# Storing every second block of converted expert weights in quarters, and the output stores after a common wait

## The diff under test

Blocks of slot 0 (every even one) are converted and stored as before. Blocks of slot 1 go through a second buffer of 512 columns, `castb1`, in 4 pieces (W1) or 2 pieces (W2): each piece is cast, stored, and the next cast writes the same 512 columns again. All stores still wait for the store before them (`serialize=True`). At the end of the kernel each output store waits for the last instruction of VectorE, ScalarE, TensorE and GpSimd; before, it waited for the last write of its own chunk of `xTs`. The identity that transposes the bias is loaded as 8 x 8 in place of 128 x 128.

```diff
-        castb = sb("castb", [128, 2048], BF16)
+        castb = sb("castb", [128, 2560], BF16)
...
-            pb.fence(exempt=("stg0", "stg1", "castb0"))
+            pb.fence(exempt=("stg0", "stg1", "castb0", "castb1"))
...
-                        pb.op("gpsimd", lambda e, slot=slot: e.tensor_copy(
-                            castb[:, 0:2048],
-                            stg[:, slot * 2048:(slot + 1) * 2048]),
-                            reads=[f"stg{slot}"], writes=["castb0"])
-                        pb.dma("gpsimd", sw1_d[ex, fg, :, half * 2048:(half + 1) * 2048],
-                               castb[:, 0:2048],
-                               "ppw", reads=["castb0"], serialize=True)
+                        if slot == 0:
+                            pb.op("gpsimd", lambda e: e.tensor_copy(
+                                castb[:, 0:2048], stg[:, 0:2048]),
+                                reads=["stg0"], writes=["castb0"])
+                            pb.dma("gpsimd",
+                                   sw1_d[ex, fg, :, half * 2048:(half + 1) * 2048],
+                                   castb[:, 0:2048],
+                                   "ppw", reads=["castb0"], serialize=True)
+                        else:
+                            for qr in range(4):
+                                pb.op("gpsimd", lambda e, qr=qr: e.tensor_copy(
+                                    castb[:, 2048:2560],
+                                    stg[:, 2048 + qr * 512:2048 + (qr + 1) * 512]),
+                                    reads=["stg1"], writes=["castb1"])
+                                pb.dma("gpsimd",
+                                       sw1_d[ex, fg, :,
+                                             half * 2048 + qr * 512:
+                                             half * 2048 + (qr + 1) * 512],
+                                       castb[:, 2048:2560],
+                                       "ppw", reads=["castb1"], serialize=True)
...
+                            for qr in range(2):
+                                pb.op("gpsimd", lambda e, qr=qr: e.tensor_copy(
+                                    castb[:, 2048:2560],
+                                    stg[:, 2048 + qr * 512:2048 + (qr + 1) * 512]),
+                                    reads=["stg1"], writes=["castb1"])
+                                pb.dma("gpsimd",
+                                       sw2_d[ex, dc, :,
+                                             qt * 1024 + qr * 512:
+                                             qt * 1024 + (qr + 1) * 512],
+                                       castb[:, 2048:2560],
+                                       "ppw", reads=["castb1"], serialize=True)
...
-            idf32x = lsb("idf32x", [128, 128], F32)
+            idf32x = lsb("idf32x", [8, 8], F32)
...
-            pb.dma("sync", idf32x[:, :], idf32_d[:, :], "dmisc", writes=["idf32x"])
+            pb.dma("sync", idf32x[:, :], idf32_d[0:8, 0:8], "dmisc", writes=["idf32x"])
...
+        final_waits = [("dv", pb.cnt["dv"]), ("sc", pb.cnt["sc"]),
+                       ("pe", pb.cnt["pe"]), ("gp", pb.cnt["gp"])]
         for dc in range(DCH):
-            pb.dma("gpsimd", out_t[dc], xch(dc), "dst", reads=[f"x{dc}"])
+            pb.dma("gpsimd", out_t[dc], xch(dc), "dst",
+                   reads=[f"x{dc}"], wait=final_waits)
```

More of the change, by code:

```diff
@@ L715, in emit_moe0 @@
                                writes=[f"stg{slot}"])
[L716 to L722, removed]
+                        if slot == 0:
+                            pb.op("gpsimd", lambda e: e.tensor_copy(
+                                castb[:, 0:1024], stg[:, 0:1024]),
+                                reads=["stg0"], writes=["castb0"])
+                            pb.dma("gpsimd",
+                                   sw2_d[ex, dc, :, qt * 1024:(qt + 1) * 1024],
+                                   castb[:, 0:1024],
+                                   "ppw", reads=["castb0"], serialize=True)
+                        else:
+                            for qr in range(2):
[3 more added lines that the diff above has]
+                                    reads=["stg1"], writes=["castb1"])
+                                pb.dma("gpsimd",
+                                       sw2_d[ex, dc, :,
[3 more added lines that the diff above has]
+                                       "ppw", reads=["castb1"], serialize=True)
                 pb._dep_update((), [f"pp{ex}"], ("ppw", pb.cnt["ppw"]))
```

## The computation

```python
# x: (8, 2048, 1024) f32; D = 1024, FF = 4096, 8 experts, top 2
xn = _layernorm(x)
x = x + attn0(xn) + moe0(xn)          # layer 0
xn = _layernorm(x)
x = x + attn1(xn) + ternary_ffn(xn)   # layer 1: causal attention with 4 KV heads

def moe0(h):
    g = softmax(h @ Wr)                                   # (S, 8)
    top2_w, top2_idx = top_k(g, 2); top2_w /= sum(top2_w)
    hid = relu(einsum('bsh,ehf->bsef', h, W1))            # every expert
    expert_out = einsum('bsef,efh->bseh', hid, W2)
    return sum(take(expert_out, top2_idx) * top2_w)
```

## Where the time went without the edit

| what | value |
|---|---|
| time of the kernel before, median of 2 runs | 7131.78 us (6988.42 and 7275.14) |
| the profiled execution's own time | 6985.92 us |
| its span (slowest core; all cores 6959.2 to 6984.1) | 6984.1 us |
| TensorE matmul busy | 5322.2 us (76%) |
| GpSimd busy | 1060.0 us (15%) |
| experts, TensorE busy in 3200 to 3600 us / DMA busy share | 368.96 us of 400 / 0.74 |
| experts, TensorE busy in 4350 to 4750 us / DMA busy share | 394.46 us of 400 / 0.41 |
| TensorE idle for W1 and W2 blocks from scratch, 1633 to 3960 us | 71.1 and 72.8 us |
| the same, 3960 to 5340 us | none listed |
| eight output stores of 1 MB: issued | from 6880.70 to 6977.38 us, about 13.8 us apart |
| output store, issue to landing (median) | 4.1 us |
| GpSimd, from the end of a cast to the issue of its store | 0.54 us |

### Its profile

One profiled execution on the slowest core, in us unless ns is written; L12 is line 12 of the kernel. 1 busy time (PEld: TensorE's weight loads), 2 busy tenths in 40 slices (PEclk: granted clock), 3 DMA queues, 4 the chain that ended last, 5 costly groups with the idle time before them and its releaser, 6 DMA issues.

```text
span 6984.1 us, 83071 instructions; the slowest of 8 cores (6959.2 to 6984.1 us)
## 1 busy us (share of the span) xinstructions
PE 5322.2 (76%) x22930; PEld 2146.4 (31%) x23303; DVE 1440.8 (21%) x2660; ACT 1924.7 (28%) x2813; POOL 1060.0 (15%) x1169
## 2 busy tenths in 40 slices
PE   3566666646989999999989999999999435555546
PEld 0222222212434434434434444444444111111112
DVE  5222222222001010100101010101010543333336
ACT  0355555541111111111111112121211025554531
POOL 0233333332222222222222100000000000000000
PEclk9888777877999999999999999999999566776768
DMA  1534334346777777777777544434444000000012
GB/s 62 162 113 137 124 122 141 109 162 173 233 231 224 231 243 226 236 246 224 229 243 227 192 148 159 148 145 146 150 151 151 18 22 3 3 7 3 4 41 81
DMA packets 205108, 989.73 MB, mean 142 GB/s; under 512 B 23014, under 2 KB 33518, under 8 KB 137082
## 3 DMA queue, kind: packets, MB, share of 16 engines
q1 hardware_dynamic: 92922, 573.29, 24.0%
q0 software_dynamic: 111744, 411.09, 19.6%
HBM read 841.69 MB, written 142.61 MB: 141 GB/s over the span
## 4 chain that ended last, share of the span: by engine, by line
PE 59%; DMA 12%; ACT 11%; DVE 11%; issue 6%; DVEq 0%; ACTq 0%; SPq 0%; POOL 0%; POOLq 0%
PE bankA L747 21%; PE bankA L768 21%; ACT exp L360 7%; DMA w2buf<-sw 5%; DMA w1buf<-sw 5%; PE bankB L350 5%; PE bankA L338 2%; PE bank L493 2%; ACT rtmpB L919 1%; PE bankA L1124 1%; PE bankA L1225 1%; DVE rhl L450 1%; DVE rb L460 1%; DVE rb L1075 1%; DVE xnTs L292 1%
## 5 line engine op out<-in xcount | busy, mean ns | idle before, releaser
L768 PE MATMUL bankA<-hid,w2buf 128*128 128x512 bf16 x8028 | 1788.1, 381 | 110.7 <-DMA w2buf<-sw 72.8
L747 PE MATMUL bankA<-xnTs,w1buf 128*128 128x512 bf16 x8027 | 1796.6, 382 | 81.1 <-DMA w1buf<-sw 71.1
L755 ACT ACTIVATE hid<-bankA 128x512 bf16<-128x512 f32 x1024 | 611.3, 597 | 3144.7 <-PE bankA L747 3144.7
L768 PEld LDWEIGHTS bankA<-hid,w2buf 128*128 128x128 bf16 x8192 | 797.8, 98 | 1101.0 <-issue 166.4
L747 PEld LDWEIGHTS bankA<-xnTs,w1buf 128*128 128x128 bf16 x8192 | 799.8, 98 | 1087.3 <-issue 157.2
L360 ACT ACTIVATE exp<-bankA,colpool 128x1024 bf16<-128x1024 f32 x832 | 907.5, 1113 | 498.0 <-PE bankA L338 468.2
L776 DVE TENSOR_TENSOR mtmp<-bankA,cbs 128x512 f32<-128x512 f32 x256 | 177.1, 692 | 3398.7 <-PE bankA L768 3398.7
L716 POOL CAST castb<-stg 128x1024 bf16<-128x1024 f32 x256 | 268.3, 1048 | 1457.1 <-DMA stg<-l0w 1457.1
L699 POOL CAST castb<-stg 128x2048 bf16<-128x2048 f32 x128 | 245.7, 1919 | 1004.9 <-DMA stg<-l0w 1004.9
L110 POOL DMA_DIRECT2D stg<-l0w x384 | 332.1, 865 | 221.3 <-DVE wkbf L310 203.2
L350 PE MATMUL bankB<-exp,vG 128*65 128x512 bf16 x640 | 260.8, 471 | 130.8 <-DVE exp L371 74.5
(11 more groups left out here) (218 smaller groups left out, 3230.7 us busy)
## 6 DMA issues: line engine op xcount, KB each, us to landing
w1buf<-sw SPq DMA_DIRECT2D x256, 1024.0 KB, 6.8
w2buf<-sw SPq DMA_DIRECT2D x256, 1024.0 KB, 6.8
stg<-l0w POOLq DMA_DIRECT2D x128, 1024.0 KB, 7.5
stg<-l0w POOLq DMA_DIRECT2D x256, 512.0 KB, 5.9
sw<-castb POOLq DMA_DIRECT2D x128, 512.0 KB, 3.1
sw<-castb POOLq DMA_DIRECT2D x256, 256.0 KB, 3.4
xTs<-xT SPq DMA_DIRECT2D x8, 1024.0 KB, 17.3
wtf<-l1wt SPq DMA_DIRECT2D x16, 512.0 KB
```

What stands on the lines that cost most here:

```text
L747: e.matmul(bnk[:, :], w1buf[:, slot * 4096 + dc * NT + fp * 128: slot * 4096 + dc * NT + (fp + 1) * 128], xnch(dc)[:, t0:t0 + NT], start=( ...
L755: pb.op("scalar", lambda e, f=f, bnk=bnk: e.activation(hid[:, f * NT:(f + 1) * NT], bnk[:, :], AF.Relu), reads=[bkkey], writes=[f"hid{f % ...
L768: e.matmul(bnk[:, :], w2buf[:, slot * 4096 + fc * 128:slot * 4096 + (fc + 1) * 128], hid[:, fc * NT:(fc + 1) * NT], start=(fc == 0), stop= ...
```

## A guess before measuring

TensorE sets the time until the conversion stream overspends its 930 us slack: experts end 180 to 210 us later, less some eased weight waits, plus 27 us for output stores, giving 7190 us, from 7030 to 7360 us.

## Measured

The edit cost 3.0% of the run time.

The changed kernel is slower: its time is 1.0305 times that of the kernel before, 95% interval 1.022 to 1.039. The median over all 11 executions is 7366.55 us (7190.32 to 7605.41), and 7175.58 us over 10 executions before.

A forecast was written before the change was run, and what follows sets the result against it.

The forecast's parts named there:

- its mechanism: In the conversion stream, every piece but the last waits for its store to land, spending more than some 930 us to spare.
- the last expert's turn: On TensorE, the last expert starts near 4880 us, with experts from 1633.3 us taking about 465 us each.
- the base of the sum: The time before the change to which the loss is added: 6986 us, the profiled execution before.
- Conversion per expert: In the stream: about 520 us in attention, 700 us beside the experts, perhaps 670 us as eased DMA load shortens loads.
- The landing of a 128 KB store: Per piece in the stream: an estimated 2.4 us in attention and 4.0 us beside the experts.
- The slack: Time by which the conversion stream runs ahead of the last expert's start: some 930 us.
- The last expert's weights: End of the stream: ready near 5170 us, or 5110 us since it speeds up while TensorE stands still.
- the forecast delay: At the experts' end: near 5550 us in place of 5340 us, 180 to 210 us later.
- Less waiting for weights: On TensorE in the experts: some weight waits ease, taking an unstated amount off the 180 to 210 us.
- The tail: After the last addition: eight output stores of 4.1 us each, 33 us where 6.7 us stood, 27 us more.
- The way to no slowdown: Pieces land under 3 us, conversions take under 600 us, only the tail remains: 7015 us; within 2% had chance 0.35.
- The smaller identity: The identity that transposes the bias, loaded as 8 x 8: saves next to nothing.

## Looking back

### Why the prediction was right in its mechanism and where its numbers failed

**The main cause.** The changed kernel is 3% slower because every second block of converted weights is stored in pieces, each of which must land before the next is cast and stored. This makes 320 waits of GpSimd for a store, 902 us in all. The conversion stream ends at 5194 us instead of 3948 us, after the last expert's turn (the moment at which TensorE gets to that expert), and TensorE stands still for 58 us before the seventh expert and 165 us before the eighth. With a buffer and a semaphore of its own for each piece, the same 704 stores left no such wait, the stream ended at 4361 us, TensorE waited for weights at most 7.1 us at a time on any core, and the kernel took 7031 to 7079 us beside 6998 to 7017 us of the kernel before. With buffers of their own but the stores still in order, 878 of the 902 us of waits stayed and the stream ended at 5029 us. So the order of the stores is enough to keep the round trips; the reuse of the buffer adds that the cast, too, waits for the landing. Another 20 us come from the output stores.

**Direction and size: the base of the sum was too low.** The prediction took 7190 us for the likeliest time, which is some 204 us on top of the 6986 us of the profiled execution before; its range went up to 7360 us. The median over all executions, 7366.6 us, lies 6.6 us above that range. The step that failed is the base: it was one of the kernel's fastest times, while two executions already had a median of 7131.8 us, and ten have 7175.6 us. Added to 7175.6 us, the same 204 us give 7380 us. So the loss itself was sized well; it measured 191 us between the medians and 236 us between the profiled executions, and 7190 / 6985.9 = 1.029 lies in the measured interval of 1.022 to 1.039.

**Conversion per expert: 520 us right, 670 us beside the experts too low.** Predicted were about 520 us per expert (48 blocks) in attention, and 700 us beside the experts, lowered to 670 us because the eased DMA load should shorten the loads. In attention the trace after has 130 blocks loaded from 212 to 1625 us, 10.87 us each or 522 us per expert. Beside the experts it has 254 from 1625 to 5196 us, 14.06 us each or 675 us. But that average holds the two long waits of TensorE, in which 23 blocks, all but one of them the smaller W2 blocks, took 9.5 us each. Outside them 231 blocks took 14.5 us each, or 697 us per expert: 700 us was right, and the lowering did not come. The landing of a 128 KB store was put at 2.4 and 4.0 us; its medians are 2.1 and 3.3 us. That overestimate and the cast of 0.61 us, put at 0.5, partly cancel. The Trainium skill's page "DMA: Bandwidth & Descriptors", section "Anatomy of one DMA — SWDGE (gpsimd) path", has a transfer issued by GpSimd cost a nearly constant 2.0 us plus its bytes at 436 GB/s. By that a quarter of 512 KB would land in an estimated 2.3 us; the 2.1 us in attention are near it, and the 3.3 us beside the weight loads are not.

**The last expert's turn: wrong.** The prediction had the last expert begin near 4880 us and the experts end at 5340 us. It took 5330.2 us, the last start of the line that opens a token tile, for the end of the experts. It is the start of the last tile, and each expert has four: three tiles of 112.9 us before it, the last expert begins at 4991.3 us, the earlier start in this row of the kernel before, from 4940 to 5010 us:

```profile
L728 PE MATMUL bankB<-cT,selb x2: 587/640/692, 4991.3 to 4991.9; 8*128 8x512 f32 x2
```

Its last product is read out at 5442 us. The slack was about 1040 us, not 930.

**The last expert's weights: 84 us later than forecast.** The prediction had them ready near 5170 us, and at 5110 us once the stream speeds up while TensorE stands still; the last store was issued at 5193.5 us. Against the right turn of 4991 us the forecast 5110 us would have given a delay of about 120 us. So the forecast delay of 180 to 210 us came close to the measured 214.5 us by luck: a turn 111 us too early and weights 84 us too early offset each other.

**Less waiting for weights: nearly nothing.** The prediction let some of the waits for weights ease, as the stream loads the DMA engines less at a time. Without the two long ones the waits are 293.6 - 57.8 - 164.7 + 67.1 = 138.2 us, and were 143.9 us.

**The tail: right in kind, mis-sized.** The prediction added eight output stores of 4.1 us one after another, 33 us, and so 27 us more than before. Issued together they landed within 26.5 us, 3.3 us each, so they overlapped in part, and the tail grew by 20 us. With the stores issued chunk by chunk again, the last issue left 6.4 us to the end.

**The way to no slowdown did not come, but it exists.** It asked for pieces that land in under 3 us beside the experts and conversions of under 600 us; they took 3.3 us (median) and 675 us. With the W2 blocks whole and only W1 in pieces the stream ended at 4787 us, and the kernel took 7041.5 and 7046.2 us although 516 us of waits stayed in the stream.

**What stays open.** The smaller identity was not tried alone; only 1.4 us of the difference lie in the stages between the experts and the tail, in one of which it is used. The 20 us of the tail are read from traces and not confirmed by times. One buffer with a semaphore for each piece was not run.

### What to carry to other kernels

A stream that runs ahead has a slack: from its last item to the moment at which that item is needed. Work out that moment with care (the start of the first tile that needs it, not the last row of the stage), for in these runs waits added to the stream cost little up to it and were paid in full after it. A transfer cut into pieces through one buffer or one ordered semaphore turns one hidden landing into several exposed ones, and here it took both a buffer and a semaphore per piece to hide them again: a buffer for each piece alone left 878 of 902 us of waits.

### What the runs showed of the hardware that I had not expected

- A quarter of the bytes lands only about 1 us sooner: 3.3 us for 128 KB against 4.1 us for 512 KB beside the weight loads (medians from 1625 to 5196 us), and 2.1 against 3.1 us in attention.
- GpSimd begins a store some 0.54 us after what releases it, be that a cast or the landing of another store, and casting early does not hide that: with four buffers each piece saved about the 0.61 us of its cast and no more.
- Eight output stores of 1 MB in flight together took 26.5 us, 3.3 us each, though one alone lands in 4.1 us; their own landings have a median of 13.4 us.
- TensorE comes back from a long wait at half its clock. From 5050 to 5196 us it did nothing, and the granted clock was 0.50 in that stretch (1.2 of 2.4 GHz). After the 57.8 us wait before the seventh expert the granted clock was 0.50 from 4562 to 4565 us and 1.00 from 4570 to 4600 us. Its first ten weight loads there are 0.43 us apart, while the 169 matmuls of that stretch take 38.76 / 169 = 0.229 us each on average, so I estimate the cost at some 2 us.
